# Fixed PSUM banks for the key blocks of a causal attention layer, with scores, squares and gate and up chunks in another order

## The diff under test

- Ring A is given up. Fixed banks take its place: M (a double bank) holds blocks 1 and 3 of both heads, S (one bank of a neighbouring pair of banks) block 2 of head 0 and the transposed queries, and the other bank of that pair, O, block 2 of head 1 and the attention output; W (a double bank) holds block 0 of both heads and the gate and up chunks. Q is one bank for all query projections. L is the S bank for the last pair's attention output. After the pairs, the three single banks are a ring Z.
- All scores of a pair are computed in one go, in the order M, S, W, and the query projection follows. Exponentials go in the same order, over 1024, 512 and 1024 columns (before: 896, 896 and 768).
- ScalarE takes the squares of the projected queries behind all three exponentials (before: ahead of the third).
- VectorE copies the previous attention output out ahead of scaling the queries (before: behind it and behind the gate and up product).

```diff
-            s["D"] = Ring(s["d_full"], s["d_free"], banks_d)
-            s["A"] = Ring(s["a_full"], s["a_free"], banks_a)
+            s["Q"], s["O"] = Ring(s["q_full"], s["q_free"], banks_d[0:1]), Ring(s["o_full"], s["o_free"], banks_d[1:2])
+            s["L"] = Ring(s["l_full"], s["l_free"], banks_d[2:3])
+            s["S"] = Ring(s["s_full"], s["s_free"], banks_d[2:3])
+            s["M"], s["W"] = Ring(s["m_full"], s["m_free"], banks_a[1:2]), Ring(s["w_full"], s["w_free"], banks_a[0:1])
+            s["Z"] = Ring(s["e_full"], s["e_free"], [banks_d[n] for n in (0, 2, 1)])
...
                 def scores(n):
+
                     pe.wait_ge(s["q_lo"].sem, s["q_lo"].at(b, n + 1))
-                    for c in range(2):
-                        pe.wait_ge(A.free.sem, A.fillable(b, ("probs", n, c)))
-                    sl = [A.slot(("probs", n, c)) for c in range(2)]
-                    side_by_side([sl[c][:, 0:512] for c in range(2)], 0, n, 0)
-                    for ins in side_by_side([sl[c][:, 512:896] for c in range(2)], 1, n, 128):
-                        ins.then_inc(A.full.sem, A.full.add(1))
-
-                def late_scores(n):
-                    pe.wait_ge(A.free.sem, A.fillable(b, ("probs", n, 2)))
-                    sl = A.slot(("probs", n, 2))
-                    side_by_side([sl[:, c * T:c * T + 256] for c in range(2)], 2, n, 256)
-                    side_by_side([sl[:, c * T + 256:c * T + 384] for c in range(2)], 3, n, 384)[-1].then_inc(A.full.sem, A.full.add(1))
+                    pe.wait_ge(M.free.sem, M.fillable(b, ("probs", n, 0)))
+                    sl = M.slot(("probs", n, 0))
+                    side_by_side([sl[:, c * T:c * T + 384] for c in range(2)], 1, n)
+                    side_by_side([sl[:, c * T + 384:c * T + 512] for c in range(2)], 3, n).then_inc(M.full.sem, M.full.add(1))
+                    pe.wait_ge(S.free.sem, S.fillable(b, ("probs", n, 1)))
+                    if n > 1:
+                        pe.wait_ge(O.free.sem, O.emptied(b, ("o", n - 2)))
+                    side_by_side([bank[:, 0:256] for bank in (S.slot(("probs", n, 1)), banks_d[1])], 2, n).then_inc(S.full.sem, S.full.add(1))
+                    pe.wait_ge(W.free.sem, W.fillable(b, ("probs", n, 2)))
+                    sl = W.slot(("probs", n, 2))
+                    side_by_side([sl[:, c * T:c * T + 512] for c in range(2)], 0, n).then_inc(W.full.sem, W.full.add(1))
...
 # values1(n) also waits until S is empty of the scores of pair n + 1
+                    pe.wait_ge(S.free.sem, S.emptied(b, ("probs", min(n + 1, NP - 1), 1)))
+                    ring = L if n == NP - 1 else O
+                    pe.wait_ge(ring.free.sem, ring.fillable(b, ("o", n)))
...
 # TensorE, pair n
                     scores(n)
                     if n + 2 < NP:
                         project_q(n + 2)
-                    late_scores(n)
                     if n + 1 < NP:
                         turn_q(n + 1)
-                    if n < 2:
+                    if n + 1 < HC:
                         gate_up(n + 1)
                     if n:
                         values1(n - 1)
                         if n % 2 == 0:
                             sums1(n // 2 - 1)
...
 # ScalarE, pair n
-                    exp_of(n, 0)
-                    exp_of(n, 1)
+                    for third in range(3):
+                        exp_of(n, third)
                     if n + 2 < NP:
                         squares(n + 2)
-                    exp_of(n, 2)
                     if n + 1 < NP:
                         q_turned(n + 1)
-                    if n < 2:
+                    if n + 1 < HC:
                         gate_up(n + 1)
...
 # VectorE, pair n
+                    if n:
+                        values_out(n - 1)
                     if n + 2 < NP:
                         q_unit(s, n + 2, b)
-                    if n < 3:
+                    if n < HC:
                         silu_up(n)
-                    if n:
-                        values_out(n - 1)
```

More of the change, by code:

```diff
@@ L94 @@
              picked=1, back=16 * NT, added=1)
-PER_C = dict(squared=6, d_full=24, d_free=23, a_full=34, a_free=34, own=18, var=1, veps=1, rstd=1,
+PER_C = dict(squared=6, q_full=6, q_free=6, o_full=7, o_free=7, l_full=1, l_free=1, s_full=15, s_free=15, m_full=8, m_free=8, w_full=11, w_free=11,
+             e_full=10, e_free=9, own=18, var=1, veps=1, rstd=1,
              sums=6, lens=6, q_lo=8, h1=3, masked=24, pv=4, g_free=2, inverted=1, fin=1, stored=16)
-CREDITED = dict(q_lo=1, d_free=1, a_free=1, g_free=1, sums=1, h1=1, r_free=1, added=1, stored=1, pv=1,
+CREDITED = dict(q_lo=1, q_free=1, o_free=1, l_free=1, s_free=1, m_free=1, w_free=1, e_free=1, g_free=1, sums=1, h1=1, r_free=1, added=1, stored=1, pv=1,
                 xt_free=1, y_full=1, y_free=1, staged=2, out0=1, out1=1, out2=1, out3=1)
@@ L257, in sem @@
             return ctx.enter_context(nc.semaphore(name))
-        banks_d = [ctx.enter_context(nc.psum_tensor(f"ring_d{n}", [P, T], F32)) for n in range(DR)]
+        pair = ctx.enter_context(nc.psum_tensor("pair", [P, 2 * T], F32))
+        banks_d = [ctx.enter_context(nc.psum_tensor("ring_d0", [P, T], F32))[:], pair[:, T:2 * T], pair[:, 0:T]]
         gather = ctx.enter_context(nc.psum_tensor("gather", [P, T], F32))
@@ L699, in turn_x @@
                 if behind:
-                    pe.wait_ge(SC["a_free"].sem, SC["A"].emptied(b - 1, ("probs", NP - 1, 2)))
+                    pe.wait_ge(SC["m_free"].sem, SC["M"].emptied(b - 1, ("probs", NP - 1, 0)))
+                    pe.wait_ge(SC["w_free"].sem, SC["W"].emptied(b - 1, ("probs", NP - 1, 2)))
                 for name, src, ready in (("xa.T", xa, s["xa"]), ("xn.T", xn, s["xn"])):
@@ L744, in attend @@
                 s = SC
-                D, A = s["D"], s["A"]
-                for name in ("d_full", "a_full", "pv"):
+                Q, O, L, S, M, W, Z = (s[k] for k in "QOLSMWZ")
+                for name in ("q_full", "o_full", "l_full", "s_full", "m_full", "w_full", "e_full", "pv"):
                     s[name].restart()
@@ L751, in project_q @@
                 def project_q(n):
-                    pe.wait_ge(D.free.sem, D.fillable(b, ("q", n)))
-                    q_of(n, D.slot(("q", n))).then_inc(D.full.sem, D.full.add(1))
+                    pe.wait_ge(Q.free.sem, Q.fillable(b, ("q", n)))
+                    q_of(n, Q.slot(("q", n))).then_inc(Q.full.sem, Q.full.add(1))
                 def gate_up(c):
-                    pe.wait_ge(A.free.sem, A.fillable(b, ("gu", c)))
-                    sl = A.slot(("gu", c))
+                    pe.wait_ge(W.free.sem, W.fillable(b, ("gu", c)))
+                    sl = W.slot(("gu", c))
                     [mm(sl[:, n * T:(n + 1) * T], w_gu[:, n, c * P:(c + 1) * P], part, start=(part is x_hi), stop=(part is x_lo))
-                     for n in range(2) for part in (x_hi, x_lo)][-1].then_inc(A.full.sem, A.full.add(1))
+                     for n in range(2) for part in (x_hi, x_lo)][-1].then_inc(W.full.sem, W.full.add(1))
                 def turn_q(n):
@@ L765, in turn_q @@
                     else:
[L766 to L770, removed]
+                        pe.wait_ge(Q.free.sem, Q.emptied(b, ("q", n)))
+                    pe.wait_ge(S.free.sem, S.fillable(b, ("q.T", n)))
+                    turn(S.slot(("q.T", n)), lambda i: two_heads(n, i)).then_inc(S.full.sem, S.full.add(1))
@@ L772, in side_by_side @@
+                def side_by_side(outs, j, n):
                     for last, (k_part, q_part) in enumerate(((0, q_hi), (0, q_lo), (1, q_hi))):
-                        ins = [mm(outs[c], k_stack[of_half(c), k_part, j * P:(j + 1) * P], q_part[of_half(c), n % QB, first:T],
+                        ins = [mm(outs[c], k_stack[of_half(c), k_part, j * P:(j + 1) * P], q_part[of_half(c), n % QB, j * P:T],
                                   start=(last == 0), stop=(last == 2)) for c in range(2)]
-                    return ins
+                    return ins[-1]
@@ L800, in values1 @@
+                    sl = ring.slot(("o", n))
                     [mm(sl[D1 * c:D1 * c + D1, j * P:T], v1[:, j, :], p_of(n, c, j), start=(j == 0), stop=(j == NT - 1))
-                     for j in range(NT) for c in range(2)][-1].then_inc(D.full.sem, D.full.add(1))
+                     for j in range(NT) for c in range(2)][-1].then_inc(ring.full.sem, ring.full.add(1))
                 def sums1(m):
@@ L835, in attend @@
                 pe.wait_ge(s["h1"].sem, s["h1"].at(b, HC))
-                pe.wait_ge(D.free.sem, D.fillable(b, "ffn"))
-                sl = D.slot("ffn")
+                pe.wait_ge(Q.free.sem, Q.emptied(b, ("q", NP - 1)))
+                pe.wait_ge(Z.free.sem, Z.fillable(b, "ffn"))
+                sl = Z.slot("ffn")
                 [mm(sl[:, i * P:(i + 1) * P], h1[:, c, i * P:(i + 1) * P],
                     w_down[:, c * P:(c + 1) * P], start=(c == 0), stop=(c == HC - 1))
```

(76 more changed lines are left out.)

23 lines of the change are left out of this document (11 added, 12 removed).

## The computation

```python
xn = layernorm(x)
# attention: 16 heads of 64, one key and value head shared by all
xa = layernorm(xn, g1); q = xa @ Wq.T; k, v = split(xa @ Wkv.T)
q, k = l2norm(q * 16) * 4, l2norm(k) * 4          # per head
attn = softmax(causal(q @ k.T))                   # 512 x 512
attention = layernorm((attn @ v) @ Wout.T, g2)
# feed-forward, 384 hidden, weights times 1/127
h = silu(xn @ w_gate.T) * (xn @ w_up.T)
x = x + attention + h @ w_down.T
```

## Baseline

| | |
|---|---|
| median of 3 runs | 1351.73 us (1345.3 to 1352.2) |
| profiled execution, its own time | 1352.31 us |
| profiled execution, span | 1350.3 us |
| TensorE matmuls busy | 1197.0 us, 89% |
| TensorE weight loads busy | 814.6 us, 60% |
| VectorE busy | 896.5 us, 66% |
| ScalarE busy | 673.1 us, 50% |
| GpSimd busy | 466.9 us, 35% |
| mean granted TensorE clock | 0.956 |

### Profiler output for the unedited kernel

How to read it: one execution, slowest core, us unless ns; L and a number is a source line. 1 busy time by engine, 2 the same in 40 slices (tenths; PEclk the granted TensorE clock), 3 DMA queues, 4 the chain that set the end, 5 groups by cost and what they waited for, 6 DMA issues and landing times.

```text
span 1350.3 us, 27031 instructions
## 1 busy us (share of the span) xinstructions
PE 1197.0 (89%) x8812; PEld 814.6 (60%) x8812; DVE 896.5 (66%) x2474; ACT 673.1 (50%) x1294; POOL 466.9 (35%) x695
## 2 busy tenths in 40 slices
PE   4999999999999966983799898998989889899896
PEld 2656656666666636882566657666566665666654
DVE  6988988888888836553456557566575655655644
ACT  2766676666766632541452643525435354353540
POOL 4221222222122136551352542534425344252340
PEclk8999999999999976996799899999999989999999
DMA  2300100100100025230000000000000000000000
GB/s 74 91 18 17 24 17 17 24 17 16 25 17 17 17 65 162 62 58 20 1 9 1 16 0 8 8 0 15 1 8 8 0 12 4 3 13 0 8 2 8
DMA packets 34597, 29.78 MB, mean 22 GB/s; under 512 B 5984, under 2 KB 27104, under 8 KB 34528
## 3 DMA queue, kind: packets, MB, share of 16 engines
q1 hardware_dynamic: 32224, 24.22, 6.6%
q0 software_dynamic: 2304, 4.72, 1.7%
HBM read 13.72 MB, written 6.82 MB: 15 GB/s over the span
## 4 chain that ended last, share of the span: by engine, by line
PE 38%; issue 12%; ACT 5%; POOL 5%; DVE 3%; DMA 3%; POOLq 1%; ACTq 0%; DVEq 0%
PE ring_a L465 15%; PE ring_d L465 13%; PE gather L465 7%; ACT arena L1400 3%; DMA arena<-tokens_x,tokens_now 2%; PE ring_a L469 2%; ACT xn_all L1380 1%; POOL arena L1116 1%; POOL v_aug L1057 1%; POOL q_len L1163 1%; DVE arena L1916 0%; DVE k_rows L1844 0%; ACT k_rows L1339 0%; ACT arena L1372 0%; POOL klen L1169 0%
## 5 line engine op out<-in xcount | busy, mean ns | idle before, releaser
L1255 ACT ACTIVATE arena<-ring_a 128x384 f32<-128x384 f32 (+1 forms) x512 | 252.5, 550 | 139.1 <-PE ring_a L465 139.0
L1400 ACT ACTIVATE arena<-ring_a 128x896 f32<-128x896 f32 (+1 forms) x192 | 163.3, 885 | 206.7 <-PE ring_a L465 206.7
L1531 DVE CUSTOM_DVE_ANT_0 arena<-ring_d,arena 128x512 bf16<-128x512 f32 (+1 forms) x391 | 231.4, 614 | 38.0 <-PE ring_d L465 31.8
L1027 POOL TENSOR_SCALAR_AFFINE_SELECT arena<-arena 128x512 f32<-128x512 f32 x128 | 81.5, 637 | 357.4 <-ACT arena L1255 357.4
L465 PE MATMUL ring_a<-rows,k_rows 64*128 64x512 f32 (+3 forms) x1536 | 160.4, 342 | 43.8 <-ACT xn_all L1380 26.4
L465 PE MATMUL ring_a<-q_max,rows 128*128 128x384 f32 (+1 forms) x512 | 195.5, 385 | 0.9 <-ACT arena L1255 0.5
L465 PEld LDWEIGHTS ring_a<-rows,k_rows 64*128 64x128 f32 x1536 | 120.8, 192 | 81.4 <-ACT xn_all L1380 29.3
L1163 POOL TENSOR_TENSOR q_len<-q_sum,exponents 128x8 f32<-128x8 f32 x64 | 105.2, 1644 | 182.3 <-DVE q_sum L1820 182.3
L465 PE MATMUL ring_d<-rows,q_rows 128*128 128x512 f32 (+1 forms) x391 | 161.2, 414 | 6.1 <-DVE mx L1531 3.3
L465 PE MATMUL ring_d<-arena,v_aug 128*64 128x512 f32 (+3 forms) x1024 | 150.2, 438 | 0.0
L465 PE MATMUL ring_a<-arena,v_aug 128*32 128x384 f32 (+1 forms) x1024 | 122.8, 551 | 1.9 <-POOL arena L1027 1.0
(11 more groups left out here) (226 smaller groups left out, 1983.8 us busy)
## 6 DMA issues: line engine op xcount, KB each, us to landing
rows<-k_rows SPq DMA_DIRECT2D x128, 64.0 KB, 2.0
arena<-in_w SPq DMA_DIRECT2D x2, 2048.0 KB, 14.1
slots_y<-arena SPq DMA_DIRECT2D x40, 64.0 KB, 1.6
x_all<-in_x SPq DMA_DIRECT2D x8, 256.0 KB, 3.8
tokens_x<-xn_all SPq DMA_DIRECT2D x1, 2048.0 KB, 9.6
out<-o_t SPq DMA_DIRECT2D x8, 256.0 KB, 2.3
arena<-tokens_x,tokens_now POOLq DMA_INDIRECT x40, 2.9
wq_sb<-in_wq_t SPq DMA_DIRECT2D x1, 512.0 KB, 4.8
```

What stands on the lines that cost most here:

```text
L1027: pool.affine_select(out=v, in_=v, compare_op=ALU.is_ge, fill=0.0, base=0, pattern=[[0, HG], [1 if late else -1, P]], channel_multiplier=- ...
L1255: act.activation(probs[:, t % NT, h, 0:many], A.slot(("cols", c))[:, 0:many], ACT.Exp).then_inc(A.free.sem, A.free.add(1))
L1400: act.activation(dst, src, ACT.Exp).then_inc(A.free.sem, A.free.add(1))
L1531: dve.tensor_tensor_reduce(dump[:, h % 2, 0:many], M.slot(("max", n))[:, 0:many], masks[:, m, at:at + many], 1.0, LOWEST, ALU.add, ALU.max ...
```

## Timing with the edit

Faster: a run takes 3.6% less time than it did.

The changed kernel takes 1299.97 us (median of 4 runs, 1299.48 to 1301.04) against 1351.97 us before on the same chip: 52 us less, a ratio of 0.9638 with a 95% interval of 0.9608 to 0.9667. The forecast was 1328 us, in a range of 1311 to 1347 us. The direction was right and the gain is twice what was forecast.

The account below looks back on a forecast made before the run. The prediction took TensorE to bound the second layer: 1351.7 us, less 28 us of waits at the ends of each batch's pairs, plus 4 us for misses of the new coupling, gives 1328 us, range 1311 to 1347 us.

Parts of the forecast that it names:

- In its middle pairs the change can win nothing.: Middle pairs of heads, second layer: TensorE's matmuls follow each other without a gap, so no gain there.
- The waits at the two ends of the pairs: Ends of a batch's eight pairs: matmuls wait for ScalarE to empty a ring bank; 3.5 us a batch, 28 us won.
- a coupling: Query projection needs the single bank that the previous pair's normalization must have left; 4 us charged in all for misses.
- the start of pair 0: Wait before pair 0's scores, 1.69 us: only block 0 still waits for the gate and up bank; shrinks by about 1.4 us.
- pairs 6 and 7: Late scores, waits of 1.07 and 1.00 us: only block 2's short bank is waited for; 1.0 us won for both.
- The place of the squares: Squares come after all exponentials; normalization with them should end 6.0 to 6.3 us behind a pair's scores, projection due at 6.3.
- The strongest way to the other side: Normalization chain of ScalarE, VectorE, GpSimd, VectorE 1 us late in six pairs, 6 us a batch: 1372 us; slower by over 0.5%: 0.09.

## Looking back

### Why the forecast had the right direction and half the size

**The main cause.** The changed kernel is 52 us faster because all scores of a pair can run in one go in banks of their own. Three parts add up. TensorE's marked waits for other engines are 21 us shorter over the eight batches (49.5 us before, 28.4 us after). TensorE needs less time for the same matmuls, as it goes once less from 64-row to 128-row matmuls and back in the six pairs with a projection (a middle pair's TensorE work took 3.64 in place of 3.93 us; 0.29 us x 6 pairs x 8 batches = 14 us is the estimate from it). And its clock no longer falls inside the layer (7.7 us in the first six periods of batches, more in the first batch). These are 43 us of the 52; the rest, about 9 us, is small unmarked waits and the first batch, which was not taken apart further. With the query projection put back between the scores, and nothing else undone, the gain was gone: 1353.2 us, against 1300.0 us changed and 1352.0 us before. Set against the forecast, the 28 us that it lacks are 12 us in the middle pairs and 8 us of clock, both put at nothing, 6 us more than forecast in the other pairs, and about 2 us in the first batch.

**"In its middle pairs the change can win nothing."** This step failed. The forecast took a TensorE without marked idle time for one that cannot go faster. Pairs 2 to 5 fell from 8.55, 6.38, 8.58 and 6.38 us to 8.31, 5.95, 8.22 and 5.94 us, 1.47 us a batch or 12 us in all. Most of it is the change between 64-row and 128-row matmuls. A matmul of 4 columns added between the scores cost 0.21 us in a pair when it used 64 rows like its neighbours and 0.45 us when it used 128, so two changes cost up to 0.24 us (what the larger matmul itself costs more is in it). The Trainium skill, "TensorEngine Tiling (Array Packing)", section Key Properties, says that changing the tiling mode, and not just the tile, drains TensorE; the traces agree in that such a change takes time, about 0.12 us each by halving these 0.24 us.

**"The waits at the two ends of the pairs, 3.5 us in each batch, 28 us; against it a coupling, 4 us."** The net of 24 us came out at 30 us: pairs 0, 1, 6 and 7 gained 3.76 us a batch, 2.6 us of it in marked waits and about 0.5 us in fewer changes of rows in pairs 0 and 1. By parts: the start of pair 0 gained 0.74 us where 1.4 was given, since its scores now wait 0.94 us for the low part of the queries; pairs 0 and 1 gained 1.72 us together where 1.1 was given; pairs 6 and 7 gained 1.30 us where 1.0 was given. One part was too large and two too small, so the nearness of the sum is partly luck. The coupling through the one bank Q exists, but in pair 1 only: the projection waits 0.77 us there, 5.3 us in seven batches, about 6 us in eight where 4 was charged. In the middle pairs the normalization comes in time, as the forecast reckoned it would.

**The place of the squares.** The forecast named it only as a risk. It is a part of the gain: with ScalarE's squares ahead of the third exponential again the kernel took 1325.9 us. ScalarE then waits for the projection before that exponential, and bank W is emptied too late for the next gate and up chunk (a wait of 1.24 us).

**The clock.** This term was missing, which puts it at nothing without a reason. In the kernel before, the granted clock was 0.68 from 840 to 845 us, behind the waits of pairs 0 and 1, and full at the same place of the next batch; batches with one such fall took 1.4 us more than the 85.2 us of those without, batches with two took 2.5 us more. With only the wait for the gate and up bank put first again in pairs 0 and 1 (1.76 in place of 0.94 us and 1.68 in place of 1.02 us), the falls came back in most batches: periods of 80.76 us without and of 82.1 to 82.2 us with one, 1317.1 us in all. The Trainium skill, "TensorE: Matmul & The Clock Gate", section HAM oscillation, tells of TensorE idling between bursts and starting the next one at the low clock, with waits of 3 to 5 us for a DMA in its example. The traces agree in kind only: here the waits were under 2 us, in a stage that is busy for 90% of the time.

**The strongest way to the other side** was the normalization of the queries 1 us late in each of six pairs, which would have made 1372 us. It did not come, but the run with the projection ahead of the last block of scores shows how close it is: moved up by that block (0.8 us), the projection waited 0.67 to 0.74 us for its bank in pairs 1, 2 and 4.

### What to carry to other kernels

- A TensorE without marked idle time can still be made faster by its order. Count how often the order of the matmuls changes the number of array rows that they use, and compare start to start of equal groups of matmuls, not their durations.
- Fixed banks, merged work and the order on the other engines are one change: each alone cost time here or gave nothing (+95 us for the merged scores in the old ring, no gain for the fixed banks with split scores).
- Where a busy TensorE has waits, even of 1 us and less, look at the granted clock behind them, batch by batch: equal batches of unequal length are the sign.

### What the runs showed of the hardware that was not expected

- Two changes between 64-row and 128-row matmuls cost up to 0.24 us (4.09 us with an added matmul of 128 rows against 3.85 us with one of 64 rows in the same stretch), and nothing in the profile marks them as idle time of the matmul row.
- Waits longer by 0.8 and 0.7 us at the first two pairs (1.76 and 1.68 us in place of 0.94 and 1.02 us) brought the clock's falls back in most of the batches, each worth 1.4 us; the same waits at the same place had none in one batch.
- Long single waits are not needed for it: with the projection between the scores the clock fell in five of the seven later batches (0.66 from 925 to 930 us) with no marked wait over 0.99 us in their first two pairs, where the changed kernel, with 0.94, 1.02 and 0.77 us there, had none.
- With waits of 1.0 us in every pair and 1.6 us at the first two, the mean granted clock of pairs 0 and 1 was 0.66, and the kernel lost 95 us where 36 were expected.
